# Low halves of q and k later in VectorE's order, and another order of work at the seam and at the end of an adaLN block

## What was changed

On DVE, the low half of q and k stands behind the second bias add and the third maximum of its unit. At the seam between attention and feed-forward net, PE runs the first tile's gate and up in three parts, one at the end of unit 14, one ahead of the last weighing and one behind it, and ACT runs a one-column Silu ahead of the last output copy. For the last two tiles PE makes all six transposes at once into banks 1 and 2, those of both tiles ahead of both down projections; the last down projection writes bank 0; DVE runs the reciprocal of the last two tiles ahead of the add of the tile before, and the residuals later.

```diff
+        warm = sb("warm", [P, 1])
@@ ACT, end of the attention
+            act.wait_ge(svec_made, 4)
+            nc.scalar.activation(warm[:, :], svec[:, :], ACT.Silu).then_inc(silu_warm, 1)
             evac_out(B - 1, NG - 1)
@@ ACT, feed-forward
-                if inside(-1):
+                if inside(-1) and inside(1):
                     f_evac_hT(t - 1, (j - 1) % 2, 0)
+            def f_evac_last(t, s):
+                act.wait_ge(f["hT"], 2 * t + 2)
+                act.wait_ge(f["dn"], t - 1)
+                nc.scalar.activation(f_hT[:, s, 0:3, :], whole[:, 0:3, :], ACT.Copy).then_inc(f["hTe"], 1)
+                nc.scalar.activation(f_hT[:, s, 3:5, :], whole[:, 3:5, :], ACT.Copy)
+                nc.scalar.activation(f_hT[0:64, s, 5, :], whole[0:64, 5, :], ACT.Copy).then_inc(f["hTe"], 1)
             steps(act, act_step)
-            f_evac_hT(TILES - 2, (TILES - 2) % 2, 1)
-            f_evac_hT(TILES - 1, (TILES - 1) % 2, 0)
-            f_evac_hT(TILES - 1, (TILES - 1) % 2, 1)
+            f_evac_last(TILES - 2, (TILES - 2) % 2)
+            f_evac_last(TILES - 1, (TILES - 1) % 2)
@@ DVE, attend(b, u, prep, last)
                 for what, k, g, idx in uses(b, u - 1, last) if u > 2 else ():
                     if what == "o":
                         divide(k, g, idx)
-                    if what == "p":
-                        qk_low(k, g)
                 if not bias_on_pe(v, 1):
                     add_bias(nb, v, 1)
...
                 maxima(kb, kg, tiles[2:3])
+                for what, k, g, idx in uses(b, u - 1, last) if u > 2 else ():
+                    if what == "p":
+                        qk_low(k, g)
@@ DVE, dve_step
-                if inside(-3):
+                if inside(-3) and two:
                     f_residual(*tile_at(i, j, -3), t - 3, t + 3 if three else TILES)
...
+                if not two:
+                    hq.inverse(t)
                 if before:
                     hq.add(t - 1)
-                hq.inverse(t)
+                if two:
+                    hq.inverse(t)
+                else:
+                    f_residual(*tile_at(i, j, -3), t - 3)
@@ DVE, end
+            hq.add(TILES - 1)
+            hq.take(TILES - 1)
             f_residual(B - 1, 1, TILES - 3)
-            for op in (hq.add, hq.take):
-                op(TILES - 1)
-            for t in (TILES - 2, TILES - 1):
-                f_residual(B - 1, t % QT, t)
+            f_residual(B - 1, 2, TILES - 2)
+            f_residual(B - 1, 3, TILES - 1, bank=0)
@@ PE, end of the attention
+                if u == UNITS - 2:
+                    f_gate_up(0, 0, (0,))
+            pe.wait_ge(biased_late, 2 * LEAD)
+            f_gate_up(0, 0, (S,))
             weigh(B - 1, UNITS - 1)
             for o in range(2):
                 pe.wait_ge(biased_outer[o], biases_on_dve(B - 1, UNITS - 1, o))
-            pe.wait_ge(biased_late, 2 * LEAD)
-            f_gate_up(0, 0)
+            f_gate_up(0, 0, (2 * S,))
             outputs_T(B - 1, NG - 1, misc(B - 1, "o3", True))
@@ PE, end (f_transpose_last: six transposes into banks 1 and 2)
-            f_transpose_h(TILES - 2, 1)
+            f_transpose_last(TILES - 2, 2 * (TILES - 2))
+            f_transpose_last(TILES - 1, 2 * (TILES - 1))
             f_down(TILES - 2, (TILES - 2) % 2)
-            f_transpose_h(TILES - 1, 0)
-            f_transpose_h(TILES - 1, 1)
-            f_down(TILES - 1, (TILES - 1) % 2)
+            f_down(TILES - 1, (TILES - 1) % 2, bank=0)
```

More of the change, by code:

```diff
@@ L279, in adaln_block @@
             "st_middle", "st_copied", "biased_pool", "biased_late"))
-        exp_pool = sem("exp_pool")
+        exp_pool, silu_warm = sem("exp_pool"), sem("silu_warm")
         pv_done, ot_done = sem("pv_done"), sem("ot_done")
@@ L1193, in act_step @@
                     f_evac_xT(t + 2, j % 2)
-                if inside(-1):
+                if inside(-1) and inside(1):
                     f_evac_hT(t - 1, (j - 1) % 2, 0)
+            whole = PS[:, 1:3, :].rearrange("p b n -> p (b n)")[:, 0:KD * P].rearrange("p (c n) -> p c n", n=P)
+            def f_evac_last(t, s):
[4 more added lines that the diff above has]
+                nc.scalar.activation(f_hT[0:64, s, 5, :], whole[0:64, 5, :], ACT.Copy).then_inc(f["hTe"], 1)
             f_silu(0)
             steps(act, act_step)
-            f_evac_hT(TILES - 2, (TILES - 2) % 2, 1)
-            f_evac_hT(TILES - 1, (TILES - 1) % 2, 0)
-            f_evac_hT(TILES - 1, (TILES - 1) % 2, 1)
+            f_evac_last(TILES - 2, (TILES - 2) % 2)
+            f_evac_last(TILES - 1, (TILES - 1) % 2)
         @block.vector
@@ L1558, in _, with f_residual @@
             xq = Chain("x", own_xs, f_xns, own_xs, f_xin, f_xn, f_xz, own_x, f_xr)
-            def f_residual(i, j, t, shifted=TILES):
+            def f_residual(i, j, t, shifted=TILES, bank=5):
                 dve.wait_ge(f["dn"], t + 1)
@@ L1565, in f_residual @@
                 wait(dve, f["out"], t)
-                nc.vector.tensor_tensor(own_x, PS[:, 5, 0:D], f_gb, ALU.mult).then_inc(f["yg"], 1)
+                nc.vector.tensor_tensor(own_x, PS[:, bank, 0:D], f_gb, ALU.mult).then_inc(f["yg"], 1)
                 dve.wait_ge(f["yg"], t + 1)
@@ L1906, in f_transpose_h, with f_transpose_last, f_down @@
                 last.then_inc(f["hT"], 1)
-            def f_down(t, s, chunks=range(KD)):
+            whole = PS[:, 1:3, :].rearrange("p b n -> p (b n)")[:, 0:KD * P].rearrange("p (c n) -> p c n", n=P)
+            def f_transpose_last(t, evacuated):
+                pe.wait_ge(f["hq"], t + 1)
+                pe.wait_ge(f["hb"], TILES)
+                pe.wait_ge(f["hTe"], evacuated)
+                for kc in range(KD):
+                    rows = min(P, INNER - P * kc)
+                    last = nc.tensor.transpose(whole[0:rows, kc, :], f_hq[:, P * kc:P * kc + rows], ident[:, :])
+                last.then_inc(f["hT"], 2)
+            def f_down(t, s, chunks=range(KD), bank=5):
                 if 0 in chunks:
                     pe.wait_ge(f["hTe"], 2 * t + 2)
-                    wait(pe, f["yg"], t)
+                    if bank == 5:
+                        wait(pe, f["yg"], t)
                 for kc in chunks:
                     rows = min(P, INNER - P * kc)
-                    last = nc.tensor.matmul(PS[:, 5, 0:D], f_hT[0:rows, s, kc, :], WDN[0:rows, kc, :], start=(kc == 0),
+                    last = nc.tensor.matmul(PS[:, bank, 0:D], f_hT[0:rows, s, kc, :], WDN[0:rows, kc, :], start=(kc == 0),
                                             stop=(kc == KD - 1))
```

## What the kernel has to compute

```python
h = _layernorm(x) * (1 + ca) + sa
# attention: xn = layernorm(h)*gamma+beta; tok_k, tok_q, tok_v = split(xn @ w_tok.T)
attn = (tok_attn + pos_attn[None]) / scale + bias      # bhqk, 512 x 512 a head
x = x + ga * (softmax(attn) @ tok_v)
h = _layernorm(x) * (1 + cb) + sb
# fp4_linear(x, w) = fp4(x) @ fp4(w).T; inner width 704
x = x + gb * fp4_linear(silu(fp4_linear(h, w_gate)) * fp4_linear(h, w_up), w_down)
```

## Where the time went without the edit

| what | value |
|---|---|
| median of 3 executions | 932.71 us (927.57 to 933.65) |
| profiled execution: own time, span | 933.03 us, 931.2 us |
| busy: PE, DVE, ACT, POOL | 799.3, 830.6, 644.7, 641.4 us |
| granted TensorE clock, mean | 0.963 of full speed |
| DVE maxima, L1370 (x512): busy, mean, idle just before | 342.8 us, 708 ns, 4.7 us |
| their accumulator reads, L1370 (x512) | 72.5 us, 142 ns, 0.0 us |
| DVE bias adds, L1396 (x224) | 153.0 us, 685 ns, 12.9 us |
| PE score tiles, L1741 (x512) | 200.1 us, 397 ns, 50.5 us, of which 34.4 us for DVE's maxima |

### One profiled run, no edit

How to read it: one execution, slowest core, us unless ns; L and a number is a source line. 1 busy time by engine, 2 the same in 40 slices (tenths; PEclk the granted TensorE clock), 3 DMA queues, 4 the chain that set the end, 5 groups by cost and what they waited for, 6 DMA issues and landing times.

```text
span 931.2 us, 15460 instructions
## 1 busy us (share of the span) xinstructions
PE 799.3 (86%) x4020; PEld 343.8 (37%) x4020; DVE 830.6 (89%) x2162; ACT 644.7 (69%) x1255; POOL 641.4 (69%) x685
## 2 busy tenths in 40 slices
PE   3545898898899989989989989987679999999996
PEld 1222222332332323323323323322236666666664
DVE  3799899999989989989989989998689999999983
ACT  3341698998998898898898898876535545444441
POOL 2357676986986887887788887672356666666662
PEclk9876899999999999999999999998999999999999
DMA  9886212122122122132132122120021112220310
GB/s 303 287 263 185 63 36 81 57 86 80 59 86 81 52 92 70 49 105 69 35 106 72 47 66 76 49 86 13 6 75 58 58 57 86 67 75 31 92 40 23
DMA packets 58263, 77.32 MB, mean 83 GB/s; under 512 B 8168, under 2 KB 48752, under 8 KB 58176
## 3 DMA queue, kind: packets, MB, share of 16 engines
q1 hardware_dynamic: 52096, 63.61, 22.1%
q10 hardware_dynamic: 6080, 12.73, 3.9%
HBM read 58.08 MB, written 17.97 MB: 82 GB/s over the span
## 4 chain that ended last, share of the span: by engine, by line
PE 41%; ACT 22%; issue 12%; DVE 11%; POOL 1%; DMA 1%; ACTq 1%; SPq 1%; DVEq 0%; POOLq 0%
PE PS L1873 12%; PE PS L1914 9%; ACT PT L1060 8%; PE PS L1795 5%; PE PS L1741 4%; DVE PS L1370 4%; PE PS L1778 3%; PE PS L1905 3%; ACT PM L1060 3%; ACT PT L1068 2%; DVE PT L1396 2%; ACT Xn L1074 2%; PE PS L1777 2%; ACT QHL L970 2%; DVE mx L1370 1%
## 5 line engine op out<-in xcount | busy, mean ns | idle before, releaser
L1370 DVE CUSTOM_DVE_ANT_0 PS<-PS,arena 128x512 f32<-128x512 f32 x512 | 342.8, 708 | 4.7 <-PE PS L1741 3.7
L1741 PE MATMUL PS<-KS,QS 112*128 112x512 f16 x512 | 200.1, 397 | 50.5 <-DVE mx L1370 34.4
L1060 ACT ACTIVATE PT<-PT 128x512 f32<-128x512 f32 (+1 forms) x288 | 207.6, 724 | 34.5 <-DVE PT L1396 20.9
L1778 PE MATMUL PS<-QS,KS 114*128 114x512 f16 x512 | 166.9, 388 | 21.2 <-ACT PM L1068 11.1
L708 POOL TENSOR_TENSOR PT<-PT,arena 128x512 f32<-128x512 f32 x120 | 151.5, 1272 | 35.7 <-ACT PT L1068 35.2
L1396 DVE TENSOR_TENSOR PT<-PS,arena 128x512 f32<-128x512 f32 x224 | 153.0, 685 | 12.9 <-PE PS L1778 12.2
L708 POOL TENSOR_TENSOR PM<-PM,arena 128x512 f32<-128x512 f32 x120 | 150.4, 1269 | 16.0 <-ACT PM L1068 15.7
L1795 PE MATMUL PS<-PT,Vc 128*32 128x512 f32 x768 | 141.3, 623 | 12.3 <-ACT PM L1060 5.4
L1741 PEld LDWEIGHTS PS<-KS,QS 112*128 112x128 f16 x512 | 49.9, 98 | 221.6 <-DVE mx L1370 117.5
L1873 PE MATMUL PS<-WGU,Vn 128*128 128x512 f16 (+1 forms) x576 | 126.5, 366 | 5.6 <-DVE arena L1577 2.9
L1914 PE MATMUL PS<-WDN,arena 128*128 128x256 f32 (+1 forms) x384 | 100.7, 393 | 1.9 <-ACT arena L1172 1.9
(11 more groups left out here) (176 smaller groups left out, 1319.9 us busy)
## 6 DMA issues: line engine op xcount, KB each, us to landing
qk_d<-QHL SPq DMA_DIRECT2D x32, 256.0 KB, 2.1
QS<-qk_d SPq DMA_DIRECT2D x64, 128.0 KB, 2.8
KS<-qk_d SPq DMA_DIRECT2D x64, 128.0 KB, 2.8
arena<-rows_h ACTq DMA_DIRECT2D x4, 1792.0 KB, 11.0
X<-x SPq DMA_DIRECT2D x8, 512.0 KB, 3.8
MODL<-mod_d SPq DMA_DIRECT2D x16, 256.0 KB, 3.7
wraw<-x SPq DMA_DIRECT2D x8, 512.0 KB, 3.6
x_d<-wraw SPq DMA_DIRECT2D x8, 512.0 KB, 2.9
```

The lines of the kernel that those rows point to most:

```text
L1060: nc.scalar.activation(p, p, ACT.Exp).then_inc(done, 1)
L1370: nc.vector.tensor_tensor_reduce(out=score_bank(N_S * g + t), in0=score_bank(N_S * g + t), in1=G[:, HG * g + t // QT, x0:x0 + S][:, ::-1], ...
L1741: nc.tensor.matmul(score_bank(N_S * g + t), QS[0:ROWS_S, h, P * qt:P * (qt + 1)], KS[0:ROWS_S, h, :], start=True, stop=True).then_inc(s_re ...
L1778: nc.tensor.matmul(bank, KS[0:ROWS_ST, h, P * kt:P * (kt + 1)], QS[0:ROWS_ST, h, :], start=not (j in OUTER and bias_on_pe(u, o)), stop=Tru ...
```

## A guess before measuring

The prediction took DVE to set the pace in the attention units. From 932.7 us it subtracted 12 (low halves), 3.5 (seam) and 2.5 (end), giving 914.7 us; it predicted 915 us, range 906 to 926 us.

## On the chip

Faster: a run takes 0.71% less time than it did.

| what | before | after |
|---|---|---|
| median of 13 executions each | 930.74 us (927.04 to 933.65) | 923.6 us (920.5 to 928.05) |
| ratio after to before, 95% interval | | 0.9929 [0.9908, 0.9949] |
| profiled execution: own time, span | 933.03 us, 931.2 us | 923.3 us, 921.5 us |

A forecast was written before the change was run, and what follows sets the result against it.

The forecast's parts named there:

- DVE sets the pace and nearly all of the 19.6 us stall goes: Attention units: DVE is the limit; its 19.6 us wait over 28 low halves, for ScalarE's high half, nearly all goes.
- 60% of it, 12 us, is gained: Attention units: 60% of DVE's 19.6 us stall, 12 us, is gained; DVE then waits for products, the bank frees later.
- The strongest way to the other side: Attention: shared bank freed some 0.8 us later holds PE 28 times, stall wins nothing; about 949 us; over 1% slower: 0.03.
- The seam gives 3.5 us: Between attention and feed-forward: 2.8 us of gate and up plus the table load move earlier, 4.1 us, less some holding back: 3.5.
- The end gives 2.5 us: Last two tiles: transposes move ahead of tile 30's product, last reciprocal comes about 1 us earlier; 2.5 us gained.
- The 30 other tiles keep their pace: Feed-forward half: the tiles other than those at seam and end run as fast as before, no gain or loss.

## Looking back

### Why the kernel gained a third of what was forecast

**The main cause.** Each batch of the attention holds four low halves of q and k, one for each group of heads, and in front of each VectorE (DVE) used to wait for ScalarE's high half. Moving them behind a maximum and a bias add took away all of these 19.6 us, and the attention still took nearly as long as before, because the low half of group 0 starts a train in SyncE's queue: the store of q and k, 2.2 us to its landing, four loads at 0.6 us each, and only then the store of the low half of the maxima, which has nothing to do with them. Against the unit that needs it, this last store landed 1.65 us later than before: 1.03 us because the train had moved, and 0.62 us because the unit itself began sooner. PE reached the transposed score tile that reads those maxima ahead of their landing, once a batch: 10.9 us of new waits over 7 batches, and the unit in which this falls was 5.72 us long in place of 4.04 us. With the move of the low halves alone the kernel took 933.1 us, ratio 1.002 [1.000, 1.004]; with seam and end alone 925.3 us, ratio 0.994 [0.992, 0.996]; with everything and only the maxima's store issued ahead of the four loads 915.2 us, ratio 0.984 [0.980, 0.987]; with everything and only group 0's low half back in its old place 914.2 us, ratio 0.983 [0.980, 0.987]. The last two take the wait away in different ways and land at the same time, so the cause is shown.

Point by point. Where "the attention's stretch" is said, it is from DVE's first maximum in the first unit to its first in the last unit that takes any.

- *DVE sets the pace and nearly all of the 19.6 us stall goes.* The second half is right: nothing of it is left. The units that hold low halves and those behind them became 2.2 us a batch shorter. The first half held only until PE met the late store: DVE then waited 16.1 us more in front of its maxima and bias adds, nearly all of it for PE.
- *60% of it, 12 us, is gained.* This is the step that failed. It asked what DVE would meet next and who else uses the shared bank, and not who waits for the low half's result. The attention's stretch was 527.3 us before, 525.2 us in the kernel as changed and 524.4 us with seam and end alone, so nothing can be seen of the 12 us. By DVE's own reckoning the size was about right: with the maxima's store issued ahead of the loads that stretch took 514.8 us, so 9.6 to 12.5 us less, while DVE's waits for PE at the bias adds rose from 12.2 to 18.6 us.
- *The strongest way to the other side: the bank freed later holds PE 28 times.* It named a late consumer of the low half, but the wrong one. PE waited for the bank 2.5 us in all, 6 times; the consumer that counted was the store to memory and what is queued behind it.
- *The seam gives 3.5 us.* It gave 4.7 us from the start of the last weighing to the first product behind the Silu (8.35 to 3.65 us), but some 1.4 us of that (an estimate) are TensorE's clock, of which the forecast had no term: the granted clock was 0.83 there before and 1.00 after. What is left, some 3.3 us, is close to the forecast. With gate and up put back in one piece the stretch took 3.9 us more, not the 2.8 us of two parts in three, and the granted clock was 0.77: some 1.7 us of it (an estimate) are the clock's. The early table was worth 0.8 us of its 1.28 us, since the first product stands behind the division in DVE's order, and DVE was busy with that until the product began (from 666.21 us for 0.42 us, the product at 666.58 us), while the Silu had ended at 665.95 us.
- *The end gives 2.5 us.* It gave 2.2 us (23.4 to 21.2 us). The last reciprocal came 2.5 us earlier against the last product behind the Silu, more than the 1 us forecast, but that chain wasn't what ended last alone: both last down projections now run back to back, 5.93 us, once tile 31's transposes are done.
- *The 30 other tiles keep their pace.* They did: 233.6 and 233.7 us.

The profiled spans differ by 9.7 us, more than the 6.6 us of the ratio. The attention's stretch took 527.3 us before and 524.4 us with seam and end alone, though its instructions are the same, at mean granted clocks of 0.963 and 0.970 over the span: single executions scatter by some 3 us, and the sums of a trace hold for that execution.

On the queue, the Trainium skill says, on the page "DMA: Bandwidth & Descriptors", section "Anatomy of one DMA — SWDGE (gpsimd) path", that DMA engines don't wait on semaphores and that any such wait happens on the issuing sequencer before dispatch. These traces, whose transfers went out on SyncE, agree as far as they show it: in the changed kernel's second batch the store of q and k was issued at 201.05 us, the first load, which waits for its landing, at 203.29 us, and the maxima's store at 205.78 us, 0.6 us behind the last load, though its data had been ready for 2.9 us in the mean of 7 batches. With that store moved ahead of the loads, it went out at 201.04 us and the first load at 201.73 us (there the store of q and k was issued at 198.72 us).

### What to carry to other kernels

When an instruction is moved later on a busy engine to hide its wait, follow its result and not only the engine: here it fed a store, and every transfer behind that store in the same queue moved too, also one that depended on nothing of it. In a queue that issues in order, put a small transfer with an early deadline ahead of one that has to wait. And where four like instructions are moved, look at each: one of them paid for the other three.

### What the runs showed of the hardware

A slow stretch of TensorE's clock fell in different places in the profiled executions, and at the end of the kernel it was paid nearly in full. The same 12 products of tile 29 in the changed kernel and in the one with the low halves put back (columns: stretch, PE, PEld, DVE, ACT, POOL busy, granted clock, DMA):

```profile
904.52:909.26 4.74, 4.74 (x13) 3.39 (x14) 3.16 (x4) 0.79 (x1) 2.31 (x2) 0.64 0.08 28
```

```profile
904.79:907.84 3.05, 3.05 (x13) 2.18 (x14) 2.16 (x3) 0.79 (x1) 2.31 (x2) 1.00 0.13 43
```

A granted clock of 0.64 is a mean over a stretch partly at 1.2 and partly at 2.4 GHz; full clock gives 1.7 us back, and the end took 19.6 us there in place of 21.2 us. The kernel before had such a stretch too, in the product of tile 30 (4.51 us, where the same 12 products of tile 31 took 3.05 us), so the 2.2 us between its end and the changed kernel's compare like with like. What set the place of the low stretch was not tried.

At the seam the low stretch went with the order of the work. In the three kernels that run gate and up of the first tile in one piece behind the last weighing (the kernel before, the one with only the low halves moved, the changed one with gate and up whole) the granted clock from that weighing to the first product behind the Silu was 0.83, 0.83 and 0.77; in the five that split it, it was 1.00 each time. In these five PE runs a third of gate and up just ahead of the weighing, where in the other three it had been idle for 2.6 us. That this idle time is the cause is not shown, as nothing varied it alone.

A switch of ScalarE's table cost its 1.28 us and nothing visible beside it: in the changed kernel without the early one-column Silu, the load ended at 669.55 us and the Silu started at 669.56 us; with it the load started at 663.13 us, 0.02 us behind the copy ahead of it, and the one-column Silu at 664.42 us, 0.01 us behind the load. The Trainium skill, "ScalarE: Activation LUTs", section "What ACT_TABLE_LOAD costs", has 1283 ns for the load and a drain of about 1380 ns with it, 2.66 us a switch; the load agrees, and for the drain the measurement decides: neither place shows it.
